# Two-layer graph network: the gather stages written as short loops aligned to 256 instructions, with index copies and evacuations on ScalarE

### What is the reference?

```python
def _inv_degree(idx, n):
    deg = segment_sum(jnp.ones(idx.shape[0], dtype=jnp.float32), idx, num_segments=n)
    return jnp.where(deg > 0, 1.0 / deg, 0.0)
def _typed_pass(feat, W, bias, src_idx, dst_idx, etypes, norm_per_edge, n):
    proj = jnp.einsum('ni,rio->rno', feat, W)
    m = proj[etypes, src_idx] + bias
    m = m * norm_per_edge[:, None]
    return segment_sum(m, dst_idx, num_segments=n)
m_forward = _typed_pass(feat, Wf, forward_bias, src, dst, etypes, norm_f, n)
m_backward = _typed_pass(feat, Wb, backward_bias, dst, src, etypes, norm_b, n)
s = feat @ loop_weight
return s + (s + self_bias) + m_forward + m_backward
...
h = relu(layernorm(x)); x = x + L0(h, ...)
h = relu(layernorm(x)); x = x + L1(h, ...)
```

### What was edited?

The first gather stage's streams are rewritten. TensorE's loop has 24 supertiles instead of 48. VectorE's has inner loops of four supertiles; which of its parts sort, order by source or load weights is decided when the program is built instead of by an If in the loop. The second sort has the same number of steps, two in each pair of supertiles before and one in each supertile now. All evacuations and the index copies go to ScalarE. The index buffer has four supertiles instead of eight, so a copy waits until the gathers that read it have landed, as it already did in the second gather stage. Block 0 of each pair of relations has an evacuation slot of its own, and the other 24 blocks rotate over four instead of five. `loop` puts the first instruction of a loop on a boundary of 256 instructions, in the first gather stage, the second, and in ScalarE's and VectorE's forward projections.

```diff
@@ -30,13 +30,14 @@
 S1 = 12
 T1 = 2 * SI + NQ // 2 + 1
 S2 = SI // 4 + 1
-T2 = T1 + 2 * SI + 4
 RG = 4
 RI = P // RG
 RR = COLS // RG
 RP = ST // RG
 GS = 4
 QS = 24
+QQ = QS // GS
+T2 = T1 + (2 * GS + 1) * QQ * (NQ // 4) + 5
 assert ST == GS + QS * NQ // 2 and QS % GS == 0 and QS == NB - 1
 assert ST % 2 == 0 and NQ % 2 == 0 and NB % 5 == 0 and (NB - 1) % OB == 0
 assert ST % GS == 0 and COLS % RG == 0 and ST % RG == 0 and SI == S1 * (NQ // 2) + 2 == 2 * (S2 + QS)
...
@@ -231,14 +231,25 @@
             return not isinstance(s, int) or s >= n
-        def evacuate(eng, copy, q, b):
-            n = b % 5
+        def loop(eng, first, end):
+            eng.addr_align(256)
+            return eng.Fori(first, end)
+        def place(q, b):
+            return (GS, q) if b == 0 else ((b - 1) % GS, QQ * q + (b - 1) // GS)
+        def quad_place(q, r, n):
+            return n, QQ * q + r
+        def evacuate(eng, copy, q, b, at):
+            n, use = at
             eng.wait_ge(s_proj, NB * q + b + 1)
-            if b >= 5:
-                eng.wait_ge(s_pst[n], 16 * (5 * q + b // 5))
-            elif past(q, 1):
-                eng.wait_ge(s_pst[n], 16 * 5 * q)
+            if past(use, 1):
+                eng.wait_ge(s_pst[n], 16 * use)
             copy(pstage[n].rearrange("p r f -> p (r f)"), pslots[n]).then_inc(s_pev[n], 1)
         def supertiles(eng):
...
@@ -269,13 +284,10 @@
                     yield GS * i + n, n, i
-        def eights(eng):
-            for n in range(GS):
-                yield n, n, 0, n
-            with eng.Fori(0, ST // (2 * GS)) as i:
-                for n in range(2 * GS):
-                    yield 2 * GS * i + GS + n, n % GS, 2 * i + 1 + n // GS, (GS + n) % (2 * GS)
+        def forward_quads(eng, i, u):
+            with loop(eng, 0, QQ) as r:
+                yield r, GS + 2 * QS * i + QS * u + GS * r, 2 * QQ * i + QQ * u + r + 1
         @block.sync
         def _(sp):
@@ -318,8 +330,8 @@
             def store_projections(q, d):
                 for b in range(NB):
-                    n = b % 5
-                    sp.wait_ge(s_pev[n], 5 * q + b // 5 + 1)
+                    n, use = place(q, b)
+                    sp.wait_ge(s_pev[n], use + 1)
                     sp.dma_start(pv[d][bass.ds(q - d * (NQ // 2), 1), :, b, :, :].rearrange("q p r f -> (q p) r f"),
                                  pstage[n]).then_inc(s_pst[n], 16)
...
@@ -404,17 +416,17 @@
                 if k == 2:
                     reduce_windows(1)
                 for n in range(5):
-                    pool.wait_ge(s_pst[n], 16 * 5 * (NQ // 2) * k)
-                for s, n, rnd, at in (eights(pool) if k == 1 else ((s, n, rnd, n) for s, n, rnd in quads(pool))):
+                    pool.wait_ge(s_pst[n], 16 * (NQ // 2) * k * (1 if n == GS else QQ))
+                for s, n, rnd in quads(pool):
                     if past(s, GS):
                         pool.wait_ge(s_done[k], s - GS + 1)
                     elif k == 2:
                         pool.wait_ge(s_done[1], ST)
-                    pool.wait_ge(s_rows if k == 1 else s_rows2, GS // 2 * rnd + n // 2 + 1)
+                    pool.wait_ge(s_rows[k], GS // 2 * rnd + n // 2 + 1)
                     pool.sem_inc(s_go, 1)
                     for j in range(J):
                         pool.indirect_dma_start(gbuf[:, n, j, 0:H], None, proj[k - 1][:, :],
-                                                bass.IndirectOffsetOnAxis(ap=gslot[:, at, j:j + 1], axis=0)
+                                                bass.IndirectOffsetOnAxis(ap=gslot[:, n, j:j + 1], axis=0)
                                                 ).then_inc(s_gath[k][n], 16)
@@ -507,14 +519,38 @@
                     transposed_high(b - 1)
             transposed_high(NB - 1)
-            def relations(i, next_i, every=False):
+            def take_rows(k, s, n, rnd):
+                for h in (n, n + 1):
+                    if past(rnd, 1):
+                        act.wait_ge(s_gath[k][h], 16 * J * rnd)
+                    elif k == 2:
+                        act.wait_ge(s_gath[1][h], 16 * J * (ST // GS))
+                nc.scalar.copy(gslot[:, n:n + 2, :].rearrange("p a j -> p (a j)"),
+                               (row_src if k == 1 else row_dst)[:, bass.ds(J * s, 2 * J)]).then_inc(s_rows[k], 1)
+            def forward_relations(i):
                 for u in range(2):
-                    if next_i is True or u == 0:
-                        weights_high(2 * i + u + 1, 1 - u, i + u)
+                    weights_high(2 * i + u + 1, 1 - u, i + u)
                     for b in range(NB):
-                        if every or b % 5 % 2 == 0:
-                            evacuate(act, nc.scalar.copy, 2 * i + u, b)
+                        evacuate(act, nc.scalar.copy, 2 * i + u, b, place(2 * i + u, b))
+            def backward_relations(i, last=False):
+                for u in range(2):
+                    q = 2 * i + NQ // 2 + u
+                    if not (last and u):
+                        weights_high(q + 1, 1 - u, i + NQ // 4 + u)
+                    evacuate(act, nc.scalar.copy, q, 0, place(q, 0))
+                    for r, s, t in forward_quads(act, i, u):
+                        for n in range(GS):
+                            evacuate(act, nc.scalar.copy, q, GS * r + 1 + n, quad_place(q, r, n))
+                            if n % 2 == 1 and not (last and u):
+                                take_rows(1, s + GS + n - 1, n - 1, t + 1)
+                            elif n % 2 == 1:
+                                with act.If(r < QQ - 1):
+                                    take_rows(1, bounded_to(act, s + GS + n - 1, ST - 2), n - 1, t + 1)
             def weights_high(q, par, half):
                 act.wait_ge(s_wrel[par], 16 * HK * (half + 1))
@@ -524,32 +560,25 @@
                                wraw[:, par, :, :, :].rearrange("p k r f -> p (k r f)")).then_inc(s_whi, 1)
             weights_high(0, 0, 0)
-            relations(0, True, every=True)
-            with act.Fori(1, NQ // 4) as i:
-                relations(i, True, every=True)
-            with act.Fori(NQ // 4, NQ // 2 - 1) as i:
-                relations(i, True)
-            relations(NQ // 2 - 1, False)
-            def take_rows2(s, n, rnd):
-                for h in (n, n + 1):
-                    if past(rnd, 1):
-                        act.wait_ge(s_gath[2][h], 16 * J * rnd)
-                    else:
-                        act.wait_ge(s_gath[1][h], 16 * J * (ST // GS))
-                nc.scalar.copy(gslot[:, n:n + 2, :].rearrange("p a j -> p (a j)"),
-                               row_dst[:, bass.ds(J * s, 2 * J)]).then_inc(s_rows2, 1)
+            forward_relations(0)
+            with loop(act, 1, NQ // 4) as i:
+                forward_relations(i)
+            for t in range(2):
+                for n in range(0, GS, 2):
+                    take_rows(1, GS * t + n, n, t)
+            with act.Fori(0, NQ // 4 - 1) as i:
+                backward_relations(i)
+            backward_relations(NQ // 4 - 1, last=True)
             act.wait_ge(s_wmm[1], 1)
             for n in range(0, GS, 2):
-                take_rows2(n, n, 0)
+                take_rows(2, n, n, 0)
             for b in range(NB):
                 act.wait_ge(s_mean, b + 1)
                 nc.scalar.copy(acc[:, b, :], iota[:, 0:1].to_broadcast([P, AW])).then_inc(s_zero[1], 1)
-            with act.Fori(1, ST // GS) as i:
+            with loop(act, 1, ST // GS) as i:
                 for n in range(0, GS, 2):
-                    take_rows2(GS * i + n, n, i)
+                    take_rows(2, GS * i + n, n, i)
         @block.tensor
@@ -723,17 +752,18 @@
                 own(b)
             pe.wait_ge(s_selfadd, NB)
-            def project(q, u, b, d):
-                n = b % 5
-                if b >= 5 or past(q, 1):
-                    pe.wait_ge(s_pev[n], 5 * q + b // 5)
+            def project(q, u, b, at, d):
+                n, use = at
+                w = wsp[:, u, :, :, :] if isinstance(u, int) else wsp[:, bass.ds(u, 1), :, :, :].rearrange("p o c k f -> p (o c) k f")
+                if past(use, 1):
+                    pe.wait_ge(s_pev[n], use)
                 if d:
                     nc.tensor.matmul(pslots[n].rearrange("p (r f) -> p r f", r=2), ones_k[:, :],
                                      bias_k[:, 1:2, :].to_broadcast([P, 2, H]), start=True, stop=False)
                 for m, (a, c) in enumerate(PARTS):
                     for kk in range(HK):
-                        last = nc.tensor.matmul(pslots[n], hT[:, a, kk, b * P:(b + 1) * P], wsp[:, u, c, kk, :],
+                        last = nc.tensor.matmul(pslots[n], hT[:, a, kk, b * P:(b + 1) * P], w[:, c, kk, :],
                                                 start=(not d and m == 0 and kk == 0), stop=(m == 2 and kk == HK - 1))
                 last.then_inc(s_proj, 1)
...
@@ -749,17 +779,16 @@
```

(104 more changed lines are left out.)

### What does the profiler show before the change?

The page is one execution under the profiler, slowest core; times in us unless marked ns, Lnnn a source line. Parts: engine busy times, 40 slices in busy tenths (PEclk is TensorE's granted clock), DMA queues, the critical chain, the costliest instruction groups (busy, mean ns, idle before and its releaser), DMA issues.

```text
span 3992.8 us, 70159 instructions
## 1 busy us (share of the span) xinstructions
PE 3356.2 (84%) x18784; PEld 2861.0 (72%) x18785; DVE 2630.8 (66%) x3841; ACT 1035.2 (26%) x1668; POOL 2315.8 (58%) x2363
## 2 busy tenths in 40 slices
PE   6899999999999994799677777888867777787776
PEld 2799999999999994688556556666646566675654
DVE  3599999999999997677667665333354444444444
ACT  2455555555555553444100000000010000000000
POOL 0455555555555551000477666777777777777775
PEclk9999999999999997899899888999989999999999
DMA  3566666666666662256555556655533333333333
GB/s 105 165 188 186 186 184 185 183 185 181 183 181 182 179 181 61 80 205 213 164 163 158 150 150 147 178 163 158 163 116 105 104 100 101 102 101 105 104 105 114
DMA packets 325578, 595.36 MB, mean 149 GB/s; under 512 B 76984, under 2 KB 196136, under 8 KB 325416
## 3 DMA queue, kind: packets, MB, share of 16 engines
q0 software_dynamic: 137984, 411.19, 36.6%
q1 hardware_dynamic: 187432, 182.29, 14.2%
HBM read 477.86 MB, written 115.41 MB: 149 GB/s over the span
## 4 chain that ended last, share of the span: by engine, by line
PE 68%; DVE 11%; issue 10%; POOL 4%; DMA 3%; DVEq 2%; SPq 1%; ACT 1%; POOLq 0%; ACTq 0%
PE pc L626 13%; PE pa L635 13%; PE pa L674 6%; PE pg L601 4%; PE pu L608 4%; POOL fa L416 4%; PE pu L612 4%; PE pu L674 4%; PE pu L736 4%; PE pg L736 4%; PE pg L674 3%; DVE tops L1098 3%; PE pc L621 2%; DVE key L1101 2%; DMA fa<-proj,gslot 2%
## 5 line engine op out<-in xcount | busy, mean ns | idle before, releaser
L416 POOL DMA_INDIRECT fa<-proj,gslot x1568 | 1501.6, 958 | 943.6 <-issue 431.6
L399 POOL DMA_INDIRECT fa<-ptab,slot x784 | 809.6, 1033 | 693.5 <-issue 316.5
L635 PE MATMUL pa<-fa,onehot 128*128 128x258 f32 x1760 | 470.1, 415 | 229.2 <-DVE onehot L915 136.9
L626 PEld LDWEIGHTS pc<-ws,hr 128*128 128x128 f32 x4704 | 608.8, 189 | 17.8
L626 PE MATMUL pc<-ws,hr 128*128 128x256 f32 x4704 | 616.0, 280 | 0.0
L915 DVE SCALAR_TENSOR_TENSOR fa<-pc,base,src_f 128x512 f32<-128x512 f32 x406 | 303.5, 750 | 453.4 <-PE pa L674 336.0
L635 PEld LDWEIGHTS pa<-fa,onehot 128*128 128x128 f32 x1760 | 347.7, 204 | 336.9 <-issue 282.6
L674 PE MATMUL pa<-fa 128*128 128x258 f32 x1568 | 374.3, 381 | 0.0
L674 PEld LDWEIGHTS pa<-fa 128*128 128x128 f32 x1568 | 297.6, 190 | 45.3
L674 PE MATMUL pu<-fa 128*128 128x258 f32 x784 | 201.8, 401 | 121.9 <-DVE acc L972 74.9
L465 ACT CAST hr<-fa 128x1024 fp32r<-128x1024 f32 x196 | 206.3, 1053 | 323.7 <-DVE fa L921 323.7
(11 more groups left out here) (145 smaller groups left out, 5063.0 us busy)
## 6 DMA issues: line engine op xcount, KB each, us to landing
proj<-fa SPq DMA_DIRECT2D x400, 256.0 KB, 2.4
fa<-in_ea_t SPq DMA_DIRECT2D x392, 128.0 KB
fa<-proj,gslot POOLq DMA_INDIRECT x1568, 2.8
fa<-ptab,slot POOLq DMA_INDIRECT x784, 3.7
fa<-in_Wrel SPq DMA_DIRECT2D x32, 256.0 KB, 3.1
ptab<-fa SPq DMA_DIRECT2D x25, 256.0 KB, 2.0
res<-in_x SPq DMA_DIRECT2D x1, 3072.0 KB, 14.8
out<-res SPq DMA_DIRECT2D x4, 768.0 KB
```

The costliest lines, as they stand in the source:

```text
L399: pool.indirect_dma_start(pbuf[:, n % 2, j, :], None, ptab[:, :], bass.IndirectOffsetOnAxis(ap=slot[:, n, j:j + 1], axis=0)).then_inc(s_ga ...
L416: pool.indirect_dma_start(gbuf[:, n, j, 0:H], None, proj[k - 1][:, :], bass.IndirectOffsetOnAxis(ap=gslot[:, at, j:j + 1], axis=0)).then_i ...
L626: last = nc.tensor.matmul(pc[:, j, :], uT[:, par, a, kk, j * P:(j + 1) * P], w2s[:, c, kk, :], start=False, stop=(j == jj + 1 and n == 2 a ...
L635: last = nc.tensor.matmul(pa[:, bank, 0:width], keys[:, at, j, :], rows[:, j, :], start=(n == 0), stop=(n == len(todo) - 1))
```

### What were the times without the change?

| | us |
|---|---|
| time, median of 3 runs | 3997.79 (3995.38 to 4002.27) |
| profiled execution, its own time | 3994.6 |
| profiled execution, its span | 3992.8 |
| mean granted TensorE clock | 0.958 |
| busy: PE / PEld / DVE / ACT / POOL | 3356.2 / 2861.0 / 2630.8 / 1035.2 / 2315.8 |

### Did it help?

Change in run time: +0.40%.

| | before | after |
|---|---|---|
| time, median of 8 runs each, us | 3998.5 (3994.1 to 4002.3) | 4014.5 (4008.2 to 4017.1) |
| ratio, 95% interval | | 1.0040 (1.0029 to 1.0051) |
| profiled execution: span, us | 3992.8 | 4004.7 |

The kernel became 0.4% slower. The two traces, whose spans differ by 11.9 us, show where. The first fence is of the changed kernel, the second of the kernel before. They are rows of the views of the node table, the index buffer and the sums: count, shortest, median and longest duration in ns, then the start of the first and the last one in us.

What follows compares the result with a forecast made beforehand. GpSimd's queue of gathers was taken to bound the kernel where the change acts. Gains of 17 (earlier start), 18 (stalls) and 4 us (second gather stage) summed to 39 us, so 3959 us, range 3930 to 3988.

Steps and rivals of the forecast that it cites:

- an earlier start of the gathers: First gather stage's start: ScalarE's index copies let gathers start near 1898 instead of 1932.29; 17 us won, not 34.
- stalls inside the first gather stage: First gather stage, first half: short loops and a VectorE without evacuations should remove some 18 us of GpSimd's waits.
- the second stage: Second gather stage: instructions kept, only the place of its loops changes; at most 5 us, 4 in the sum.
- layer 0, counted at nothing: Layer 0: the prediction does not mention it and its sum has no term for it.
- GpSimd's queue of gathers: Both gather stages: four gathers per supertile, 5.0 us, bound the kernel; 980 to 995 us for each stage.
- The way to end slower that was named: Single index buffer's refill costs GpSimd 1 us per pair of supertiles: 98 us, near 4060 us; slower had chance 0.08.

### Why the prediction of a faster kernel was wrong

Forecast were 3959 us, 39 us less than before; measured were 4014.5 us, 0.4% more. The forecast was a sum of 17 us from an earlier start of the gathers, 18 from stalls inside the first gather stage and 4 from the second stage; the traces gave 1.7, -3.2 and 0.7, and layer 0, counted at nothing, lost 8.9. **The main cause is the padding in front of the aligned loops, which the engines execute.** A NOP is an instruction that does nothing, and the padding is made of them. VectorE ran through 76 to 217 NOPs (4.0 to 10.9 us) and ScalarE through up to 232 (9.7 us) between blocks of 24 supertiles, TensorE waited up to 15.6 us for one-hot matrices, and GpSimd, which bounds the stage, waited in turn. With only the padding branched over, the first gather stage took 998.7 instead of 1029.2 us and the kernel 0.9944 of the time before instead of 1.0040 (3972.8 us). The alignment itself brought nothing: with none at all the ratio was 0.9944 too.

- *GpSimd's queue of gathers bounds both gather stages, at 5.0 us a supertile.* Right. In the first one, its waits above the gap of 0.31 us that stands before any gather were 30.3 us before, 36.1 after and 7.5 with the padding branched over, and the stage followed them nearly one to one (1026.0, 1029.2, 998.7 us; 998.7 us are 5.1 a supertile).
- *Short loops and a VectorE without evacuations should remove some 18 us of stalls.* The main step that failed: it took the alignment as free. The stage became 3.2 us longer. The mechanism itself is there and was put too low: without the padding the stage is 27 us shorter than before. Which of its parts (short loops, no Ifs, copies on ScalarE) gives how much was not tried. The raw records show one part: in the kernel before, VectorE executes nothing for 3.8, 6.4 and 3.1 us behind the three branches back to the head of its loop of 48 supertiles (at 2201, 2470 and 2706 us), and with short loops and no alignment such silences are gone. The forecast also misread TensorE's longest idle time, 16.2 us, as a stall of the long loop. It was the wait for the first gathered rows at the start of the stage (the 15.79 us in the timeline below). Between 1950 and 2490 us TensorE's longest idle time before the loading of a one-hot matrix was 6.1 us before and 16.0 after the change (total, times, longest):

```profile
PEld pa L635 <- issue: 153.4, 60, 6.1
```

```profile
PEld pa L664 <- issue: 182.2, 81, 16.0
```

- *The gathers start 34 us earlier once ScalarE copies the indices, of which 17 us count.* Failed, by misreading. The chain between 1896 and 1931 us showed only VectorE's sort steps, and I took TensorE to be done. But TensorE's last forward projections ran beside them. This is TensorE's timeline of the kernel before; after the last one comes an idle time of 15.79 us:

```profile
1921.14 2.88 PE L736 MATMUL pg<-hr 128*128 128x512 f32 x12
1923.86 1.52 PE L736 MATMUL pc<-hr 128*128 128x512 f32 x6
1941.17 3.80 PE L635 MATMUL pa<-fa,onehot 128*128 128x258 f32 x8 [15.79 <-DMA fa<-proj,gslot]
```

  The gathers read what these projections store, so they could not go before about 1928 us. Two waits ended within 4 us of each other, and only the later one was on the chain. In the changed kernel the chain of waits that leads to the first gather ends with the store of the last projection and not with VectorE's sort, and the gain was 1.7 us:

```profile
1938.68 2.07 DMA proj<-fa
...
1941.06 0.79 issue
1941.84 0.94 POOL fa L428
```

- *Nothing changes in layer 0* (unsaid, but in the sum as 0). Wrong by 9 us. The smaller index buffer moved all tensors allocated behind it by 64 bytes, and TensorE, which is busy for the whole of layer 0, took 7068 instead of 7017 ns for a supertile whose edges stay in one block. With only the buffer's old size put back, layer 0 took 1395.7 instead of 1405.8 us and the kernel 1.0023 of the time before.
- *The way to end slower that was named: the single index buffer, refilled behind ScalarE's evacuations, costs GpSimd 98 us.* Not so: its waits for index copies were 22.8 us in 23 times (21.0 in 49 before), and 10.4 with the padding gone.
- *The second gather stage wins at most 5 us, 4 in the sum.* It took 0.7 us less, which is no gain that can be told from chance: the kernel before with an unused tensor added took 1.9 us less in the same stretch.

Another explanation was tested too: that VectorE's wait for the next weights, which now stands at the head of each block, took the gain. With the weights split at a block's end and the padding left in, the stage took 1015.0 us, so 14.2 of the 30.5 us came back. VectorE's wait and its padding stand in one row, so taking either shortens it.

In the Trainium skill, the page "Runtime: NRT & Kernel Launch", section on instruction fetch mechanics, says that instructions come in blocks of 256 and that a taken branch out of the two blocks held waits for a fetch. The silences of 3.1 to 6.4 us behind VectorE's branches to a far loop head agree with it, though no record says what they are. By it, alignment could matter as well. No run here shows a gain from it: aligned with the padding branched over and not aligned at all, the ratio was 0.9944.

What stays open: the padding's removal is worth 38 us by the two ratios and 30 us in the stage by the traces. The changed kernel's other runs lie some 7 us above its profiled one (4006.9 us), and with the padding branched over the profiled run was the slowest of four (3977.4 us), so the traces show the smaller difference; no trace of the other runs shows where theirs lies. Open is also what in the addresses lengthens layer 0.

### What carries over to other kernels?

When code is aligned, ask what fills the gap and how often an engine passes it: in front of a loop that is entered once it costs some us in all, inside an outer loop it is paid each time, and the profile shows it only as "issue"; look into the raw records for NOPs. Before a wait is called won, look for the second wait that ends just before it: the chain shows only the last. And changing a buffer's size moves all tensors behind it, so put the old size back before blaming the code. Last, before a long idle time is put down to a loop, look at where in the stage it stands.

### What did the runs show of the hardware?

- A NOP took about 50 ns on VectorE (217 in 10.93 us), 42 ns on ScalarE (207 in 8.69 us) and 73 ns on TensorE (102 in 7.46 us), each time up to the next other instruction.
- VectorE executed nothing for 3.8, 6.4 and 3.1 us behind the branches back to the head of its loop of 48 supertiles, and for 3.0 and 3.1 us behind two of the branches over the padding.
- The same matmuls, at the same granted clock of 1.00 between 600 and 1490 us, took 282 instead of 280 ns with the SBUF tensors allocated behind the index buffer, part of their operands among them, 64 bytes lower, 10 us over layer 0. With these tensors 64 bytes higher than before the matmuls took 281 ns, but layer 0 did not get longer (1397.0 against 1396.9 us).
